# A decoder layer with a selective scan: scans per chunk with decays in PSUM, attention in pairs, half of the gathers moved

## What was changed

Decays go into three PSUM banks, one chunk (512 columns) each, and the scan runs per chunk. The program is laid out in 68 slots, one for each of 64 chunk scans and four more. Attention units come in pairs, a pair every 6 slots, and share two banks for scores and transposed probabilities. Of the two own tiles, one is still transposed and gathered by VectorE; the other is multiplied by C on GpSimd and summed by TensorE into a PSUM bank that stays open from the D product on. Products of ones and zeros are put between TensorE's work. The position bias enters the scores by transposes in place of three bf16 products; the softplus correction moves from GpSimd to VectorE; the convolution reads PSUM.

```diff
-STAGE = [0, 1, 0, 1, 0, 2, 3, 4, 1, 0, 2, 3]
+STAGE = [0, 1, 2, 3, 0, 1, 2, 3, 0, 1, 4, 5]
+EARLY = 4
+RELOAD_AFTER = {8: 4, 10: 5, 12: 6, 14: 7}
+CHUNKS = DS * EC
+SLOTS = CHUNKS + 4
+DA_BANKS = 3
+FIRST_UNIT, UNIT_EVERY, WINDOW_GAPS = 4, 3, 0
+SCORES_AHEAD = 2
+WARM_FIRST, WARM_STATE, WARM_PROBS, WARM_VALUES, WARM_TURN, WARM_OUT = 12, 2, 2, 1, 2, 2
+WARM_QUANT = 36
+WARM_LAST, LAST_SLOTS = 3, 55
+FIRST_SIGN, SIGN_EVERY = 2, 2
+def max_slot(a):
+    return FIRST_UNIT + 2 * UNIT_EVERY * (a // 2) + a % 2 + min(a // GROUPS, WINDOW_GAPS)
+def value_slot(a):
+    return max_slot(a) + 3
+def window_slot(w):
+    return value_slot(GROUPS * w + GROUPS - 1)
+def out_slot(w):
+    return window_slot(w) + 5
+def residual_slot(w):
+    return window_slot(w) + 7
...
 @block.gpsimd
+            def outputs(n):
+                pool.wait_ge(h_done, EC * (n + 1))
+                nc.gpsimd.tensor_tensor(h[:, n % 2, :, own_tile(0)], h[:, n % 2, :, own_tile(0)],
+                                        c_row[:, n % BROWS].unsqueeze(1).to_broadcast([P, EC, P]), ALU.mult)\
+                    .then_inc(hc_done, 1)
...
+            for s in range(SLOTS):
+                n, at = divmod(s, EC)
+                if n and at == 0:
+                    outputs(n - 1)
+                if n and n + 1 < DS and at in (1, 3):
+                    inputs(n + 1, at // 2)
...
 @block.scalar
-                for c in range(i * EH, (i + 1) * EH):
-                    last = nc.scalar.activation(da[:, n % 2, c, 1:S], delta[:, c, 1:S], ACT.Exp, scale=a_neg[:, c, n:n + 1])
+                if k >= DA_BANKS:
+                    act.wait_ge(h_done, k - DA_BANKS + 1)
+                nc.scalar.activation(bank_da[k % DA_BANKS][:], delta[:, c], ACT.Exp, scale=a_neg[:, c, n:n + 1])\
+                    .then_inc(da_done, 1)
...
 @block.vector
-                nc.vector.tensor_tensor_scan(flat(h[:, n % 2, halves(i)]), flat(da[:, n % 2, halves(i)]),
-                                             flat(b_x[:, n % 2, halves(i)]), 0.0, ALU.mult, ALU.add).then_inc(h_done, 1)
+                nc.vector.tensor_tensor_scan(h[:, n % 2, c], bank_da[k % DA_BANKS][:], b_x[:, n % 2, c], 0.0, ALU.mult, ALU.add)\
+                    .then_inc(h_done, 1)
...
-                nc.vector.scalar_tensor_tensor(acc[:, i], bank_state[i][:], c_cols[:, i, n:n + 1], acc[:, i],
-                                               ALU.mult, ALU.add).then_inc(gath_done, 1)
+                nc.vector.scalar_tensor_tensor(acc[:, 1], bank_turn[:], c_cols[:, n:n + 1], acc[:, 1], ALU.mult, ALU.add)
...
+            for s in range(SLOTS):
+                if EC <= s < CHUNKS:
+                    scan(s)
+                for a in range(UNITS):
+                    if max_slot(a) == s:
+                        row_max(a)
+                for w in range(TT):
+                    if residual_slot(w) == s:
+                        residual1(w)
+                for n in range(DS):
+                    if gather_slot(n) == s:
+                        gather(n)
+                for w in range(TT):
+                    if window_slot(w) + 3 == s:
+                        context(w)
...
 @block.tensor
-                for part in range(3):
-                    mm(s_ps[:].rearrange("p (h n) -> p h n", h=HG), ident_bf[:],
-                       bias_part[:, part].unsqueeze(1).to_broadcast([P, HG, P]), start=part == 0, stop=False)
+                for b in range(2):
+                    for j in range(HG):
+                        mm(bank_unit[b][:, j * P:(j + 1) * P], biasT[:], ident[:], is_transpose=True, start=j == 0, stop=False)
...
+            def state_T(n):
+                turn_free(("state", n))
+                if n < DS - 1:
+                    stay_warm(bank_turn, WARM_STATE)
+                pe.wait_ge(h_done, EC * (n + 1))
                 for c in range(EC):
-                    last = tr(bank_state[i][:, c * P:(c + 1) * P], h[:, n % 2, c, own_tile(i)], ident[:])
+                    last = tr(bank_turn[:, c * P:(c + 1) * P], h[:, n % 2, c, own_tile(1)], ident[:])
                 last.then_inc(state_Td, 1)
+            def add_state(n):
+                pe.wait_ge(hc_done, n + 1)
+                for c in range(EC):
+                    last = mm(bank_acc[:, c * P:(c + 1) * P], h[:, n % 2, c, own_tile(0)], ident[:],
+                              start=False, stop=(n, c) == (DS - 1, EC - 1))
+                last.then_inc(sum_mm, 1)
...
+            def add_zeros(count):
+                for _ in range(count):
+                    mm(bank_acc[:, 0:P], zeros[:], ones[:], start=False, stop=False)
...
+                if LAST_SLOTS <= s < CHUNKS:
+                    add_zeros(WARM_LAST)
+                if s == CHUNKS - 2:
+                    for i in GATE_ORDER:
+                        gate(i)
```

More of the change, by code:

```diff
@@ L73, with state_slot, sum_slot, gather_slot @@
 NCOLS = _at
-STEPS = DS + 4
-WARM_UP = 11
[L79 to L83, removed]
-DVE_INPUTS = [(0, 0), (0, 1)]
[L87 to L96, removed]
+CHUNKS = DS * EC
[3 more added lines that the diff above has]
+SCORES_AHEAD = 2
+WARM_UP = 11
+WARM_DT = 3
+WARM_FIRST, WARM_STATE, WARM_PROBS, WARM_VALUES, WARM_TURN, WARM_OUT = 12, 2, 2, 1, 2, 2
+WARM_QUANT = 36
+WARM_LAST, LAST_SLOTS = 3, 55
+FIRST_SIGN, SIGN_EVERY = 2, 2
+SIGNS_GATE = 14
+DVE_INPUTS = [(0, 0), (0, 1)]
+def max_slot(a):
[4 more added lines that the diff above has]
+    return value_slot(GROUPS * w + GROUPS - 1)
+GATE_ORDER = (1, 0)
+def out_slot(w):
+    return window_slot(w) + 5
+def residual_slot(w):
+    return window_slot(w) + 7
+def state_slot(n):
+    at = EC * (n + 1)
+    return at + (2 if at + 1 in [residual_slot(w) for w in range(TT)] else 0)
+def sum_slot(n):
+    return EC * (n + 1) + (1 if state_slot(n) % EC else 2)
+def gather_slot(n):
+    return state_slot(n) + 1
+def turn_uses():
+    uses = []
+    for s in range(SLOTS):
+        uses += [("state", n) for n in range(DS) if state_slot(n) == s]
+        uses += [("out", w) for w in range(TT) if out_slot(w) == s]
+    return uses
+TURNS = turn_uses()
+def decoder_layer(nc, xT_in, x_in, cols_in, bias_in, ident_in, bd_in, wc_in, wqkv_in, wd_in, ctxT_in, inT_in,
                   xpT_in, dtT_in, w_in, out):
@@ L188, in decoder_layer @@
         mv3 = sb("mv3", [P, OT, 2])
-        w_raw = sb("w_raw", [P, SCAN_STAGES, KC * FQ])
-        w_stage = [w_raw[:, i] for i in range(SCAN_STAGES)] + [ctx_delta[:], u[:].rearrange("p c l -> p (c l)"), xT_k[:]]
+        w_raw = sb("w_raw", [P, 2, KC * FQ])
+        w_stage = [w_raw[:, 0], w_raw[:, 1], d_a[:, 0:EC * S], d_a[:, EC * S:2 * EC * S], xT_k[:], ctx_delta[:]]
         wgT = sb("wgT", [P, WQ, KC, FQ], BF16)
@@ L202, in decoder_layer @@
         bank_dbl = bank[6]
[L203 to L210, removed]
+        bank_ccol = bank[2]
+        bank_acc = bank[7]
+        bank_skip = (bank_acc, bank[6])
+        bank_q = (bank[3], bank[4])
+        bank_k = (bank[5], bank[3])
+        bank_v = (bank[4], bank[5])
+        bank_da = bank[0:DA_BANKS]
+        bank_turn = bank[3]
+        bank_unit = bank[4:6]
         bank_val = bank[6]
-        bank_out = [bank[7]] * (TT - 1) + [bank[4]]
-        bank_z = bank[2:4]
-        bank_xq = bank[4:6]
+        bank_z = bank[4:6]
+        bank_xq = bank[2:4]
         bank_g = (bank[2], bank[3], bank[4])
@@ L550, in _ @@
             silu_u(EC - 1)
+            nc.scalar.preload_act_table_set("natural_log_exp_and_others")
             rows()
             decay_rates()
-            columns()
             for i in range(2):
-                for c in range(2 * i, 2 * i + 2):
+                for c in range(EH * i, EH * i + EH):
                     magnitude(c)
                 exponential(i)
-            for i in range(2):
                 logarithm(i)
-            for m in range(CC):
-                hidden(m)
-            for i in range(2):
-                decay(0, i)
+            hidden(0)
@@ L564, in _ @@
+            hidden(1)
+            for k in range(2):
+                decay(k)
             for m in range(CC):
                 queries(m)
+            columns()
             for m in range(CC):
                 keys(m)
-            for i in range(2):
-                decay(1, i)
+            act.wait_ge(ccol_done, 1)
+            decay(2)
             for m in range(TT // 2):
                 all_values(m)
-            for n in range(STEPS):
-                if 0 < n < DS - 1:
-                    for i in range(2):
-                        decay(n + 1, i)
+            skip_out()
@@ L577, in _ @@
+            for s in range(CHUNKS - DA_BANKS):
+                decay(s + DA_BANKS)
+                for a in range(UNITS):
+                    if max_slot(a) == s:
+                        softmax_exp(a)
+                    if max_slot(a) + 1 == s:
+                        probs_out(a)
                 for w in range(TT):
-                    if CONTEXT_STEP(w) + 1 == n:
+                    if window_slot(w) + 4 == s:
```

(202 more changed lines are left out.)

382 lines of the change are left out of this document (153 added, 229 removed).

## The computation

```python
x = layernorm(x + attention(x))          # 16 heads of 16, windows of 128, bias by relative position
x = layernorm(x + scan_branch(ctx, z=x)) # z enters as a gate
x = layernorm(x + ffn(x))                # quantised activations, signs of weights

# scan_branch: u = silu(conv(ctx @ in_proj)), delta = softplus(...), A = -exp(A_log)
# for each of 16 states n, over time t, per channel e (512 of them):
h[n, e, t] = h[n, e, t-1] * exp(delta[e, t] * A[e, n]) + delta[e, t] * u[e, t] * B[n, t]
y[e, t] = sum_n h[n, e, t] * C[n, t] + D[e] * u[e, t]
out = y * silu(z)

# ffn: xq = round(127 / max|x| * rms_norm(x)); down(silu(xq @ sign(Wg)) * (xq @ sign(Wu)))
```

## Where the time went without the edit

| what | value |
|---|---|
| time, median of 3 runs | 248.0 us (246.09 to 248.41) |
| span of the profiled execution, slowest core | 244.4 us (cores 240.4 to 244.4) |
| busy PE, DVE, ACT, POOL | 202.7, 202.5, 134.5, 141.0 us |
| mean granted TensorE clock, slowest core | 0.790 |
| chain that ended last: PE, POOL, issue, DVE | 30%, 25%, 20%, 15% |

### Its profile

One profiled execution on the slowest core, in us unless ns is written; L12 is line 12 of the kernel. 1 busy time (PEld: TensorE's weight loads), 2 busy tenths in 40 slices (PEclk: granted clock), 3 DMA queues, 4 the chain that ended last, 5 costly groups with the idle time before them and its releaser, 6 DMA issues.

```text
span 244.4 us, 2725 instructions; the slowest of 8 cores (240.4 to 244.4 us)
## 1 busy us (share of the span) xinstructions
PE 202.7 (83%) x922; PEld 138.1 (57%) x922; DVE 202.5 (83%) x213; ACT 134.5 (55%) x264; POOL 141.0 (58%) x57
## 2 busy tenths in 40 slices
PE   7798989389685799949969999984398979899980
PEld 7322534255473756745665774754385679767630
DVE  0195799999999999999999999999994458666654
ACT  2375954752793552853664574375442787299320
POOL 1001695569969996999999999999400112000002
PEclk9999689958999555785875555795557799999997
DMA  6997593010130012021025000040005999700002
GB/s 150 293 262 252 77 299 142 19 69 0 43 43 22 23 43 43 0 43 46 1 80 178 21 27 0 0 151 20 0 0 157 268 322 347 284 0 4 0 1 86
DMA packets 6270, 23.33 MB, mean 95 GB/s; under 512 B 848, under 2 KB 1232, under 8 KB 4464
## 3 DMA queue, kind: packets, MB, share of 16 engines
q1 hardware_dynamic: 5504, 19.88, 27.5%
q10 hardware_dynamic: 752, 3.28, 4.4%
HBM read 22.60 MB, written 0.56 MB: 95 GB/s over the span
## 4 chain that ended last, share of the span: by engine, by line
PE 30%; POOL 25%; issue 20%; DVE 15%; ACT 5%; DMA 3%; POOLq 0%; DVEq 0%; ACTq 0%
POOL b_x L346 21%; PE bank L1085 6%; PE bank L1097 5%; PE bank L1106 5%; DVE h L695 4%; DVE h L632 4%; PE bank L1038 3%; DMA ctx_delta<-inT_dram 3%; POOL rs L352 2%; PE bank L946 2%; PE bank L996 2%; PE bank L978 2%; POOL nm L354 2%; DVE b_x L654 1%; DVE ctx_delta L660 1%
## 5 line engine op out<-in xcount | busy, mean ns | idle before, releaser
L346 POOL TENSOR_TENSOR b_x<-u,b_row 128x1024 f32<-128x1024 f32 x30 | 116.1, 3905 | 12.2 <-DVE h L695 7.0
L695 DVE TENSOR_TENSOR_SCAN h<-d_a,b_x 128x1024 f32<-128x1024 f32 x32 | 101.6, 3214 | 0.5 <-ACT d_a L466 0.5
L1106 PE MATMUL bank<-ones 128*128 128x128 f32 x164 | 27.6, 320 | 21.3 <-DVE acc L706 20.0
L466 ACT ACTIVATE d_a<-ctx_delta,a_neg 128x511 f32<-128x511 f32 x64 | 41.1, 728 | 4.3 <-issue 3.5
L1106 PEld LDWEIGHTS bank<-ones 128*128 128x128 f32 x164 | 24.4, 224 | 30.4 <-DVE acc L706 24.9
L474 ACT ACTIVATE probs<-bank,neg_max 128x128 f32<-128x128 f32 x64 | 18.3, 371 | 38.6 <-DVE neg_max L713 38.6
L1050 PE MATMUL bank<-ident,h 128*128 128x128 f32 x128 | 25.0, 361 | 0.0
L706 DVE SCALAR_TENSOR_TENSOR acc<-bank,c_cols,acc 128x512 f32<-128x512 f32 x32 | 22.3, 736 | 3.1 <-PE bank L1050 3.1
L996 PE MATMUL bank<-xT_k,qT 32*128 32x256 f32 x64 | 24.6, 518 | 0.0
L1019 PEld LDWEIGHTS bank<-v_aug,pT 128*128 128x128 f32 x128 | 22.4, 264 | 0.2 <-issue 0.2
L1050 PEld LDWEIGHTS bank<-ident,h 128*128 128x128 f32 x128 | 22.5, 195 | 0.0
(11 more groups left out here) (136 smaller groups left out, 286.6 us busy)
## 6 DMA issues: line engine op xcount, KB each, us to landing
w_raw<-w_dram SPq DMA_DIRECT2D x5, 1024.0 KB, 10.2
b_row<-b_scratch SPq DMA_DIRECT2D x16, 256.0 KB, 3.4
w_raw<-w_dram ACTq DMA_DIRECT2D x2, 1024.0 KB, 5.6
ctx_delta<-w_dram SPq DMA_DIRECT2D x2, 1024.0 KB, 10.4
u<-w_dram SPq DMA_DIRECT2D x2, 1024.0 KB, 11.8
xT_k<-xT_dram SPq DMA_DIRECT2D x1, 1024.0 KB, 11.8
x<-x_dram SPq DMA_DIRECT2D x1, 1024.0 KB, 17.5
xT_k<-w_dram SPq DMA_DIRECT2D x1, 1024.0 KB, 16.2
```

Source lines behind the costliest of these rows:

```text
L346: nc.gpsimd.tensor_tensor(b_x[:, n % 2, halves(i)], u[:, halves(i)], b_row[:, n % BROWS].unsqueeze(1).to_broadcast([P, EH, S]), ALU.mult)\
L466: last = nc.scalar.activation(da[:, n % 2, c, 1:S], delta[:, c, 1:S], ACT.Exp, scale=a_neg[:, c, n:n + 1])
L695: nc.vector.tensor_tensor_scan(flat(h[:, n % 2, halves(i)]), flat(da[:, n % 2, halves(i)]), flat(b_x[:, n % 2, halves(i)]), 0.0, ALU.mult, ...
L1106: mm(to[:, 0:P], ones[:], ones[:], start=True, stop=True)
```

## Expected

It took the selective scan, where VectorE's scans and GpSimd's products exclude each other (8.74 us per state), as the path to beat. 248 less 26 (scan) less 18 (tail) plus 6 (TensorE) gave 210 us, range 198 to 225.

## Measured

New time over old: 0.846, so faster.

The changed kernel takes 209.4 to 209.7 us, a ratio to the kernel before of 0.846 (95% interval 0.8395 to 0.8521). Two of its four executions, in which some cores had a granted clock of 0.83 to 0.86, took 227.1 and 233.0 us; they are left out of the ratio. The profiled execution took 209.37 us, with a span of 207.4 us on its slowest core.

The account below looks back on a forecast made before the run.

Parts of the forecast that it names:

- 26 us in the scan: Selective scan: 14 states each fall from 8.74 to 6.9 us, a gain of 26 us.
- 18 us behind it: Tail from last scan's end (176.1) to the gate's filler products (198.1): 22 us, about 4 should remain.
- 6 us given back by TensorE: TensorE, busy 18.47 of 20 us at clock 0.51, gets added state accumulations and zero products; 6 us deducted.
- Both mechanisms of the gain: Decays in PSUM stop scans fighting GpSimd, 26 us; the last window's attention moves before the last scan, 18 us.
- This step: Selective scan: with decays in PSUM a scan has one SBUF source and was expected to stop fighting GpSimd.
- The step that gave a state 6.9 us: Per state, VectorE has 6.3 us of work and GpSimd 5.8; with waits between engines 6.9, against 8.74.
- Its price of 0.11 us for each product: TensorE's added accumulations and zero products, each taken as about 0.11 us at the high clock (10.05 us for 90).
- The way to a slower end: TensorE stays at low clock, its list sets slots: 12 us for 12 attention states, about 263 us; slower 0.05.

## Review

### Why the prediction was right in the total, and which steps were off

The forecast was 210 us, from 26 us in the scan, 18 us behind it, and 6 us given back by TensorE; measured were 209.4 to 209.7. Both mechanisms of the gain held. That the total came out so close is partly luck, as errors of some 3 us cancelled.

The main cause of the gain is that scans and GpSimd's products no longer exclude each other, because the decays lie in PSUM and a scan reads only one SBUF tile. The states after the first gave 19.3 of the 37.0 us by which the span fell. With the decays put back into SBUF and the rest kept, the changed kernel took 253.4 us, more than the 248 of the kernel before. A state then took 10.0 us on a core at a clock of 0.94, and VectorE was busy for 29.86 of 30.00 us. That is the sum of four scans of 1.05 us (an estimate, half of a long scan of 2.10), two of GpSimd's products of 2.27 and its new product with C of 1.27. In the changed kernel scans take 1207 ns and products 2395. This step was right. The Trainium skill, page "SBUF — State Buffer", section "Who interferes with whom", says that a VectorE instruction with two SBUF inputs contends with a GpSimd instruction that reads SBUF, and that one with at most one SBUF input, outside the modes that use both ports, does not. The trace agrees: the same scan averages 2014 to 2097 ns with its decays in SBUF, and 1207 with them in PSUM. What the decays in PSUM would bring to the kernel before without the rest of the change was not run, nor what moving half of the gathers is worth by itself.

Neither the clock nor the order does it alone. The kernel with the decays back in SBUF had the new order and the fillers (the products of ones and zeros between TensorE's work), and was no faster than the kernel before. Four products of ones per state in place of one, in the kernel before, left the time at 0.9993 of what it was (0.9962 to 1.0023): a state took 8.70 us where the clock was 0.96 and 8.76 where it was 0.50. TensorE was not what the scan stage of that kernel waited for. In the changed kernel its clock counts: without the fillers, a block of three states took 22.1 to 23.6 us at clocks of 0.92 and 0.93, and 27.2 at 0.66.

The step that gave a state 6.9 us, 6.3 of them VectorE's work, was mis-sized. Where attention runs, a state takes 8.02 us, since a block of 12 slots (three states) takes 24.07 us. VectorE works for 20.42 of it, 6.8 per state, as four row maxima and a whole window fall on three states, and it waits, 2.06 us at one place, for TensorE's sums. States without attention are shorter, so that the 15 states after the first take 7.30 on average. The 6 us deducted for TensorE stood in for this: 26 - 6 = 20 was forecast, and 19.3 measured. That is luck in part, as no list of TensorE's work stood behind the 6. Its price of 0.11 us for each product was also half of the real one: 0.11 us is what one of the 90 entries in the trace took, and a product of this kind has two entries (45 products made the 90). How much of a block TensorE's list sets, and how much the waits around the softmax, is open: taking 2.2 us of products out of a block shortened it by 1.2 us at the same clock.

The step on the stretch behind the scans read the wrong scan. It took the scan that ends at 176.1 us in the chain of waits for the last; that chain had passed to other engines there, and VectorE's timeline has the last scans from 177.88 to 182.34. Of the 22 us that the prediction counted up to the gate, 6 us were scan stage. The stretch from the last scan to the quantised transposes fell from 25.6 to 11.0 us, 14.6 us in place of the 18 forecast. Its reason was right: with attention 16 slots later the stretch took 26.3 us or more again, and cores at clocks above 0.95 spanned 217 to 221 us instead of 204 to 207. With attention only 8 slots later it took 16.0 us, but the scans ended 2 to 4 us earlier, and cores at clocks from 0.98 spanned 207 to 212. The scans gave time back as slots without attention are shorter wherever they lie. What counts is that nothing long is left behind the last scan.

A term was missing: state 0 is done 3.4 us sooner, about as much as the stretch behind the scans fell short, and this made the total right. On the way to state 0 the softplus runs on VectorE without GpSimd beside it, and a sum of two SBUF tiles of 1024 columns takes 1225 ns where it took 3348. Together: 3.4 + 19.3 + 14.6 - 0.3 = 37.0 us of span.

The way to a slower end, TensorE at the low clock, was priced at 12 us per state, and that price stays open: no block of the changed kernel itself was traced at a low clock. With the fillers in and the decays in SBUF, a block at 0.66 took 35.8 us, 11.9 per state, TensorE busy for 33.1 of it. Without fillers, blocks at 0.66 took 27.2 and 30.1 us, 9.1 and 10.0 per state, and with attention 8 slots later and the fillers in, blocks at 0.81 took 27.3, 9.1 per state. The slower end itself did not come: no execution of the changed kernel took more than 233.0 us.

### What to carry to other kernels

Where VectorE and GpSimd both work from SBUF, add the times that each takes alone. If the sum is the period (here 8.74 against 8.7 us measured), try moving one source of VectorE's instruction to PSUM; here that freed both engines at once. Look for the last instruction of a kind in the engine's own timeline, since the chain of waits shows only the pieces that it passes through. When one limit is gone, price the next one by its own list in the same stretch, waits included, before the gain is counted.

### What the runs showed of the hardware

Within one execution, cores that run the same program had granted clocks from 0.772 to 0.932 (without fillers) and spans from 202.9 to 222.1 us. With the fillers, two of four executions had all cores at 0.979 or above; without them, no core of six executions was above 0.932. The fillers made the high clock likelier, not certain. TensorE was busy for 20.00 of 20 us at a clock of 0.50 on one core of the kernel before with more ones, and for 17.38 of 20 us at 0.96 in the next stretch: a full list went with the low clock there, and a looser one with the high clock. As the same work takes longer at the low clock, this does not show which brought the other about.
